# Attention phases: value bias folded into the output bias, values copied out by ScalarE, unit weight applied in the normalising product

### What does this kernel compute?

```python
def attention(n_query, kv, Wq, Wk, Wv, Wo, bq, bk, bv, bo):      # per sequence and unit, 16 heads of 16
    q, k, v = n_query @ Wq + bq, kv @ Wk + bk, kv @ Wv + bv
    p = softmax(q @ k.T / sqrt(16))
    return (p @ v) @ Wo + bo

x = x + attention(layernorm(x), ctx, ...)            # first cross-attention
x = x + experts(layernorm(x))                        # top 2 of 8 experts, and a shared one
x = x + attention(layernorm(x), ctx, ...)            # second cross-attention
z  = layernorm(x)                                    # last layer
n1 = ln(z, ln1_g, ln1_b)
unit_probs = softmax(mean(n1, axis=1) @ mha_rw + mha_rb)          # 2 weights per sequence
x4 = z + sum over units u of attention_u(n1, n1, ...) * unit_probs[u]
x  = x4 + experts(ln(x4, ln2_g, ln2_b))              # top 2 of 8
```

### What does the change do?

- The bias of the values is no longer added where they leave PSUM. Rows of the softmax sum to one, so it is carried as `bv @ Wo` into the output bias: at the start of each attention phase TensorE makes that product with four float32 matmuls per unit, and VectorE adds it to `bo`.
- The values (fills 8 and 9, 128x512 each) are copied to `v_aug` by ScalarE instead of VectorE; they get a semaphore of their own, `v_freed`.
- In `mha` the unit's weight is multiplied into `o_tok` (a scalar_tensor_tensor in place of a tensor_tensor). The bias is weighted by ScalarE (two 128x256 activations per sequence, both units at once, `bo_scaled`) and added to the residual by GpSimd (two 128x256 additions per sequence). What VectorE does behind the output projection is one addition of PSUM and residual, instead of a bias addition and a scalar_tensor_tensor.
- The copy of the weights to `p_use` is done earlier in the step. The cross-attentions keep their `y_bias` addition.

```diff
-        bv = sb("bv", [P, U, 2, D], F32)
+        bv = sb("bv", [P, U, KC], F32)
+        bo_scaled = sb("bo_scaled", [P, U, D], F32)

+        def freed(m, k, c=0):       # fills 8 and 9 (values) are counted by v_freed, the others by fill_freed
+            f = fidx(m, k) + c
+            upto = [(FILLS0 + FILLS1)[q % FPB] in (8, 9) for q in range(f + 1)]
+            return (v_freed, sum(upto)) if upto and upto[-1] else (fill_freed, len(upto) - sum(upto))

# TensorE, once at the start of each attention phase
+                pe.wait_ge(b_loaded, B_IN)
+                for u in range(U):
+                    for z, half in enumerate((whi, wlo)):
+                        for kc in range(KC):
+                            last = pe.matmul(X[:, u * D:(u + 1) * D], bv[:, u, kc:kc + 1].to_broadcast([P, P]), half[:, u, 3, kc, :].bitcast(F32),
+                                             start=(z == 0 and kc == 0), stop=(z == 1 and kc == KC - 1))
+                last.then_inc(bo_ready, 1)
+                pe.wait_ge(bo_done, 1)
# TensorE, weigh(i)
-                    wait(pe, y_bias_done, ub(1, i - 1))
+                    wait(pe, y_bias_done if U == 1 else y_done, ub(1, i - 1))

# ScalarE
+                def values_out(m, k):
+                    if not ug_valid(m):
+                        return
+                    b = 2 * (k - 8)
+                    wait(act, fill_ready, fl(m, k))
+                    if m >= 2:
+                        wait(act, pv_done, ub(1, 4 * m - 6 + b))
+                    act.activation(v_aug[:, m % 2, b:b + 2, :, 0:HD], R[fidx(m, k) % FPB % 2][:, :].rearrange("p (b h d) -> p b h d", b=2, h=H),
+                                   ACT.Copy).then_inc(v_freed, 1)
...
+                        if U == 2 and j == 3 and ub_valid(i - 1) and (i - 1) // G % U == 0:
+                            e = i - 1
+                            wait(act, p_copied, gr(3, e // G))
+                            for u in range(U):
+                                wait(act, x_biased, U * (G * (e // (U * G)) + e % G) - U + u + 1)
+                                act.activation(bo_scaled[:, u, :], bo[:, u, :], ACT.Identity, scale=p_use[:, e % G, u:u + 1]).then_inc(bias_scaled, 1)
...
+                        if r == 0 and j == 0 and v_late:
+                            values_out(m - 1, 9)
+                        if r == 3 and j == v_slot(m):
+                            values_out(m, 8)
+                        if r == 3 and j == 3 and not v_late:
+                            values_out(m, 9)

# VectorE
+                dve.wait_ge(bo_ready, 1)
+                dve.tensor_tensor(bo[:, :, :].rearrange("p u n -> p (u n)"), X[:, 0:U * D], bo[:, :, :].rearrange("p u n -> p (u n)"), ALU.add).then_inc(bo_done, 1)
+                dve.wait_ge(bo_done, 1)
...
-                        dve.tensor_tensor(v_aug[:, m % 2, b:b + 2, :, 0:HD], r[:, :].rearrange("p (b h d) -> p b h d", b=2, h=H),
-                                          bv[:, u, :, :].rearrange("p b (h d) -> p b h d", h=H), ALU.add).then_inc(fill_freed, 1)
...
+                        if U == 2 and j == 1 and ub_valid(i - 1) and (i - 1) % (U * G) == 0:
+                            wait(dve, p_copied, gr(3, (i - 1) // G, -1))
+                            wait(dve, o_tok_done, ub(1, i - 1))
+                            wait(dve, bias_scaled, U * G * ((i - 1) // (U * G)))
+                            dve.tensor_copy(p_use[:, :, :], p_new[:, :, :]).then_inc(p_copied, 1)
...
-                                dve.tensor_tensor(o_tok[:, :, :], xv[:, :, 0:HD], o_rec[:, :].rearrange("p (h o) -> p h o", o=1).to_broadcast([P, H, HD]),
-                                                  ALU.mult).then_inc(o_tok_done, 1)
+                                rec = o_rec[:, :].rearrange("p (h o) -> p h o", o=1).to_broadcast([P, H, HD])
+                                if U == 1:
+                                    dve.tensor_tensor(o_tok[:, :, :], xv[:, :, 0:HD], rec, ALU.mult).then_inc(o_tok_done, 1)
+                                else:
+                                    if u == 0 and b == 0:
+                                        wait(dve, p_copied, gr(3, d // G))
+                                    dve.scalar_tensor_tensor(o_tok[:, :, :], xv[:, :, 0:HD], p_use[:, b, u:u + 1], rec, ALU.mult, ALU.mult).then_inc(o_tok_done, 1)
...
-                                wait(dve, y_done, ub(1, d))
-                                dve.tensor_tensor(y_bias[:, :], y_psum, bo[:, u, :], ALU.add).then_inc(y_bias_done, 1)
-                            if j == 3 and U == 2:
-                                ... (copy of p_new to p_use, waits)
-                                out = x_res[:, b, :] if u == 0 else y_out[:, b % 2, :]
-                                dve.scalar_tensor_tensor(out, y_bias[:, :], p_use[:, b, u:u + 1], x_res[:, b, :], ALU.mult, ALU.add).then_inc(y_done, 1)
+                                if U == 1:
+                                    wait(dve, y_done, ub(1, d))
+                                    dve.tensor_tensor(y_bias[:, :], y_psum, bo[:, u, :], ALU.add).then_inc(y_bias_done, 1)
+                                elif u == 0:
+                                    wait(dve, x_biased, U * (G * (d // (U * G)) + b + 1))
+                                    dve.tensor_tensor(x_res[:, b, :], y_psum, x_res[:, b, :], ALU.add).then_inc(y_done, 1)
+                                else:
+                                    wait(dve, y_stored[b % 2], 16 * (2 * (d // 8) + b // 2))
+                                    wait(dve, y_done, ub(1, d - 3))
+                                    dve.tensor_tensor(y_out[:, b % 2, :], y_psum, x_res[:, b, :], ALU.add).then_inc(y_done, 1)

# GpSimd, in program(i), ahead of nT_lo and of the parts of the maxima
+                    if U == 2 and ub_valid(i - 2) and (i - 2) // G % U == 0:
+                        d = i - 2
+                        n = U * (G * (d // (U * G)) + d % G)
+                        wait(pool, xr_loaded[d % G], gr(16, d // G))
+                        for u in range(U):
+                            wait_apart(pool, bias_scaled, n + u + 1, pool_passed)
+                            wait(pool, x_biased, n + u)
+                            pool.tensor_tensor(x_res[:, d % G, :], x_res[:, d % G, :], bo_scaled[:, u, :], ALU.add).then_inc(x_biased, 1)

# inputs
-                ... f"{name}_bv": bv, ...
+                ... f"{name}_bv": column(bv), ...
```

More of the change, by code:

```diff
@@ L190, in attention_phase @@
         z_ready, z_stored = sem("z_ready"), sem("z_stored")
-        fill_ready, fill_freed = sem("fill_ready"), sem("fill_freed")
+        fill_ready, fill_freed, v_freed = sem("fill_ready"), sem("fill_freed"), sem("v_freed")
+        bo_ready, bo_done = sem("bo_ready"), sem("bo_done")
         xT_hi_done, xT_lo_done = sem("xT_hi_done"), sem("xT_lo_done")
@@ L203, in attention_phase @@
         sp_passed, pe_passed, dve_passed, pool_passed = sem("sp_passed"), sem("pe_passed"), sem("dve_passed"), sem("pool_passed")
+        x_biased, bias_scaled = sem("x_biased"), sem("bias_scaled")
+        bo_scaled = sb("bo_scaled", [P, U, D], F32)
         mean_done, gate_done, rt_done, rt_exp_done, p_copied = sem("mean_done"), sem("gate_done"), sem("rt_done"), sem("rt_exp_done"), sem("p_copied")
@@ L242, in _ @@
                     sp.dma_start(bk[:, u, :], w["bk"]).then_inc(b_loaded, 16)
-                    sp.dma_start(bv[:, u, :, :], w["bv"].rearrange("(a b n) -> a b n", a=1, b=1).to_broadcast([P, 2, D])).then_inc(b_loaded, 16)
+                    sp.dma_start(bv[:, u, :], w["bv"]).then_inc(b_loaded, 16)
                     sp.dma_start(bo[:, u, :], w["bo"].rearrange("(a n) -> a n", a=1).to_broadcast([P, D])).then_inc(b_loaded, 16)
@@ L342, in fill @@
                     back = 1 if (U == 2 and f % FPB == 0) else 2
-                    wait(pe, fill_freed, fl(m, k, -back))
+                    wait(pe, *freed(m, k, -back))
                     if k in (0, 1):
@@ L351, in fill @@
                         if t == 0 and U == 1:
-                            wait(pe, fill_freed, fl(m, 1))
+                            wait(pe, *freed(m, 1))
                         else:
@@ L399, in weigh @@
                     wait(pe, o_un_done, ub(1, i))
-                    wait(pe, fill_freed, fl(m, 8 + b // 2))
+                    wait(pe, *freed(m, 8 + b // 2))
                     wait(pe, exp_done, ub(4, i, 4))
-                    wait(pe, y_bias_done, ub(1, i - 1))
+                    wait(pe, y_bias_done if U == 1 else y_done, ub(1, i - 1))
                     for h in range(H):
@@ L483, in fill_out @@
                         else:
-                            wait(act, fill_freed, fl(m, k))
+                            wait(act, *freed(m, k))
                             act.activation(nT_hi[:, k, :], nT[:, k, :], ACT.Copy).then_inc(xT_hi_done, 1)
@@ L649, in fill_out @@
```

(23 more changed lines are left out.)

### Where does the old version spend its time?

One profiled execution on the slowest core, in us unless ns is written; L12 is line 12 of the kernel. 1 busy time (PEld: TensorE's weight loads), 2 busy tenths in 40 slices (PEclk: granted clock), 3 DMA queues, 4 the chain that ended last, 5 costly groups with the idle time before them and its releaser, 6 DMA issues. The chain is left out here.

```text
span 3902.3 us, 99119 instructions
## 1 busy us (share of the span) xinstructions
PE 3243.2 (83%) x32004; PEld 2838.7 (73%) x32005; DVE 2508.0 (64%) x5692; ACT 1675.5 (43%) x3522; POOL 1567.9 (40%) x3040
## 2 busy tenths in 40 slices
PE   5999955699899992888885688888888982879999
PEld 4777745599799992667774577777777772879998
DVE  5888768544344443777774578787777776844444
ACT  3666621133333331555554355555555550023333
POOL 3554544264333325666662334343434336001110
PEclk8999975699999996999998799999999995589999
DMA  5677645254222225888874455555555543423332
GB/s 136 176 180 179 165 133 163 72 114 106 70 75 75 75 70 140 190 188 194 192 178 108 97 129 134 129 133 134 131 131 128 134 124 120 136 75 95 94 94 83
DMA packets 711487, 495.70 MB, mean 127 GB/s; under 512 B 85081, under 2 KB 690137, under 8 KB 711145
## 3 DMA queue, kind: packets, MB, share of 16 engines
q1 hardware_dynamic: 674969, 438.57, 42.9%
q0 software_dynamic: 36176, 52.66, 5.3%
HBM read 192.79 MB, written 93.46 MB: 73 GB/s over the span
## 5 line engine op out<-in xcount | busy, mean ns | idle before, releaser
L1565 DVE TENSOR_TENSOR experts_xT_lo<-experts_PX,experts_xT_hi 128x256 fp32r<-128x256 f32 x264 | 112.1, 425 | 477.6 <-ACT experts_xT_hi L1547 477.6
L1542 ACT ACTIVATE experts_hid<-experts_PH 128x512 f32<-128x512 f32 x264 | 157.8, 598 | 558.4 <-PE experts_PH L1502 558.4
L522 ACT ACTIVATE mha_probs<-mha_ST 128x512 f32<-128x512 f32 x512 | 297.6, 589 | 204.2 <-PE mha_ST L392 202.1
L682 DVE TENSOR_REDUCE xattn_nmax<-xattn_S 128x4 f32<-128x512 f32 x512 | 346.3, 680 | 19.2 <-PE xattn_S L380 18.8
L522 ACT ACTIVATE xattn_probs<-xattn_ST 128x512 f32<-128x512 f32 x512 | 297.0, 589 | 142.3 <-PE xattn_ST L392 141.9
L682 DVE TENSOR_REDUCE mha_nmax<-mha_S 128x4 f32<-128x512 f32 x512 | 346.3, 681 | 12.1 <-PE mha_S L380 11.8
L1526 PE MATMUL experts_PY<-experts_wd_hi,experts_hT_hi 128*128 x1056 | 319.2, 302 | 0.2
L1526 PE MATMUL experts_PY<-experts_wd_lo,experts_hT_hi 128*128 x1056 | 297.8, 282 | 0.0
L1526 PE MATMUL experts_PY<-experts_wd_hi,experts_hT_lo 128*128 x1056 | 297.3, 282 | 0.0
L380 PE MATMUL mha_S<-mha_ks,mha_qs 96*128 96x128 bf16 x2048 | 209.7, 227 | 25.3 <-DMA mha_ks<-mha_k_parts 21.8
L392 PE MATMUL xattn_ST<-xattn_qs,xattn_ks 99*128 99x128 bf16 x2048 | 204.6, 224 | 17.9 <-DMA xattn_qs<-xattn_mT 17.2
(11 more groups left out here) (300 smaller groups left out, 10329.8 us busy)
## 6 DMA issues: line engine op xcount, KB each, us to landing
xattn_qs<-xattn_q_parts SPq DMA_DIRECT2D x384, 128.0 KB, 2.5
xattn_ks<-xattn_k_parts SPq DMA_DIRECT2D x384, 128.0 KB, 2.5
mha_qs<-mha_q_parts SPq DMA_DIRECT2D x384, 128.0 KB, 2.5
mha_ks<-mha_k_parts SPq DMA_DIRECT2D x384, 128.0 KB, 2.6
expert_rows_scratch<-experts_y_out SPq DMA_DIRECT2D x136, 128.0 KB, 1.8
xattn_ctx_in<-in_ctx SPq DMA_DIRECT2D x32, 512.0 KB, 5.7
x_scratch<-xattn_y_out SPq DMA_DIRECT2D x128, 128.0 KB, 2.3
route_x_in<-x_scratch SPq DMA_DIRECT2D x32, 512.0 KB, 4.6
```

The source lines that it names most:

```text
L522: act.activation(probs[:, i % 2, HB * j:HB * j + HB, :].rearrange("p h q -> p (h q)"), ST[j % 2][:, :], ACT.Exp, scale=float(HD) ** -0.5). ...
L682: dve.tensor_reduce(nmax[:, i % 2, HB * j:HB * j + HB], S[j % 2][:, :, :], AX.X, ALU.max, negate=True).then_inc(max_done, 1)
L1542: act.activation(hid[:, i % 2, :], PH[i % 2][:, :], ACT.Gelu).then_inc(gelu_done, 1)
L1565: dve.tensor_tensor(xT_lo[:, k, :, :].rearrange("p c t -> p (c t)"), PX[k][:, 0:D], xT_hi[:, k, :, :].rearrange("p c t -> p (c t)"), ALU.s ...
```

### What were the times without the change?

| | value |
|---|---|
| time, median of 3 | 3897.64 us (3893.57 to 3907.82) |
| the profiled execution's own time, its span | 3904.01 us, 3902.3 us |
| busy over the span | PE 83%, DVE 64%, ACT 43%, POOL 40% |
| 60 to 450 us (`xattn0`), busy of 390 us | PE 358.73, DVE 314.35, ACT 244.66, POOL 199.71, PE clock 0.99 |
| 1600 to 2050 us (`xattn1`), busy of 450 us | PE 378.45, DVE 352.90, ACT 243.13, POOL 304.89, PE clock 0.94 |
| 2200 to 3100 us (`mha`), busy of 900 us | PE 796.17, DVE 697.60, ACT 489.88, POOL 371.09, PE clock 0.94 |

### What did the forecast say?

The prediction took TensorE to bound all three attention phases, its missing time mostly waits for VectorE. Its terms, -50 (mha) - 13 (second cross-attention) - 5 (first) + 8 (starts), summed to -60 us, so 3838 us, range 3798 to 3880.

### What happened to the run time?

Faster: a run takes 0.82% less time than it did.

| | before | changed |
|---|---|---|
| median of 8 | 3905.20 us | 3869.78 us (3865.84 to 3887.12) |
| ratio, 95% interval | | 0.9918 (0.9901 to 0.9935) |
| profiled execution, its span | 3902.3 us | 3873.1 us |

The change is worth 32 us by the ratio, 29 us between the two profiled executions. Each attention phase ends with its last `y_out`, so the traces can be cut there; these are single executions, and eight executions of the changed kernel lay up to 21 us apart. The second cross-attention is counted from the conversion of its weights, what lies before that is the first expert layer.

A forecast was written before the change was run, and what follows sets the result against it.

The forecast's parts named there:

- is never idle before those two, it is simply late with queued work: mha: TensorE waits for VectorE, 52.6 us for the output's low part and 19.7 us for the normalised output, because VectorE is late.
- the 50 us counted on it: mha: of the 86 us that TensorE waits for VectorE over the whole phase, 50 us were expected back.
- What bounds the phase: All three attention phases: TensorE bounds them but is not full; in mha it is busy 796 of 900 us.
- VectorE's load: mha: the change takes net about 103 of 698 us of VectorE's work per 900 us, nearly 1 us per step.
- Second cross-attention: Only the value copy leaves VectorE; 13 of 26 us of low-part waits come back, nothing of 37.7 us for split maxima.
- First cross-attention: This phase was forecast to give 5 us back.
- Starts: Three phase starts add 16 matmuls, three additions and hand-overs, an estimated 8 us more.
- The way to a slower kernel: ScalarE's copies delay exponentials and high part by 0.6 us every second step: 38 us more, with starts 3944 us; slower 0.08.
- the 33 us forecast: ScalarE in mha: some 33 us of copies and as many small scalings per 900 us, staying near 61% busy.

### Why the direction was right and the size twice too large

The forecast was 3838 us, 60 us less, in the range 3798 to 3880. The kernel took 3869.8 us and the ratio 0.9918 (0.9901 to 0.9935) makes it 32 us less. The gain is in mha, the last attention phase: 31.9 us between the two profiled executions, where 50 us had been counted for TensorE's waits for VectorE. It came mainly from two things: TensorE no longer waits for the normalised output (19.7 us in 900 us before, 0.9 us after), and the same matmuls took 10.3 us less busy time at a higher granted clock, which the forecast had not counted.

- **What failed: the sentence that VectorE "is never idle before those two, it is simply late with queued work", and the 50 us counted on it.** "Those two" are the instructions that make the normalised output and its low part. TensorE waited 60.3 us for the low part of the output and 21.2 us for the normalised output in all of mha. The second wait went away as thought. The first went only to 55.8 us, although VectorE had been relieved, so the two waits gave back some 25 us. The main cause is one place further up VectorE's queue: once in eight steps it stood at the layer-norm statistics until the single input buffer had been stored as z and loaded again, 26.6 us in 900 us before (13 times 2.0 us) and 36.7 us after the change (14 times 2.6 us). The low part comes behind the statistics in order, and this one wait per eight steps was 33.9 of the 52.6 us that TensorE waited for the low part in 900 us. A VectorE with less to do only arrives earlier at that wait. With a second input buffer, loaded earlier, and nothing else changed the wait for the low part fell from 52.6 to 26.9 us in 900 us and the kernel to 3860.9 us (ratio 0.9904, 0.9870 to 0.9938), as much as the whole change brought; with the change and the buffer it took 3824.4 us (0.9804, 0.9773 to 0.9834). The change shortens eight steps of mha by 1.82 us without the buffer and by 1.83 us with it: the reload did not hide a gain of the change, it was a part of the wait that the change could not reach.
- **The rest of that wait was not all the relieved work either.** The short waits for the low part, under 1 us each, were 18.7 us in 900 us before and 15.5 us with the change. They fell at one step in eight, from 12.4 to 8.8 us, and only where ScalarE copies the values. At another step 6.4 us stayed 6.4 us. What VectorE does there ahead of the low part is a maximum, which the change leaves to it; that this is what those waits come down to was not tested.
- **What bounds the phase: right.** TensorE was busy for 923.5 of 1048.7 us of mha before and for 913.1 of 1018.8 us after. Of the 31.9 us that mha gained, 19.5 us are less idle time of TensorE, 10.3 us are the same 11524 matmuls in less busy time at a granted clock of 0.96 instead of 0.94, and 2 us lie ahead of its first scores. The forecast had no term for the clock; without it the miss would have been larger, so a third of what came was luck. After a stall of 2.29 us the granted clock was 0.61 over the next 4.4 us. That long waits between bursts of matmuls send the array back to its lower clock is what the Trainium skill says in "TensorE: Matmul & The Clock Gate", section "HAM oscillation"; the trace agrees with its direction, and with the second buffer, which removes the stalls at the reload, the clock in mha was 0.98 without the change and 0.99 with it.
- **VectorE's load: right in kind, too large.** 103 us per 900 us, so about 120 us over the phase, were to go; its busy time in mha went from 803.4 to 712.0 us, 91.3 us less. Some 18 us of the difference are instructions that did not change and took longer beside GpSimd, which now adds the bias (734 ns each). The small product for the router rose from 160 to 357 ns; 14 of its 32 ran into such an addition and ended about 0.02 us behind it. The normalisation of the input rose from 420 to 546 ns; 16 of its 64 ran into another instruction of GpSimd, the low part of the keys, and ended 0.15 us behind it. With the additions left out and the weighting as before, 2 of 64 did.
- **Which part brought it.** With the folded bias alone the kernel took 3898.2 us (0.9981, 0.9964 to 0.9998). With the fold and the value copies on ScalarE it took 3881.7 us (0.9942, 0.9924 to 0.9961), with the fold and the new weighting 3884.0 us (0.9945, 0.9924 to 0.9966). On top of the fold the copies shortened mha by 16.4 us, the weighting by 10.5 us and both together by 25.5 us in one profiled execution each; which is the larger is not told from the scatter. The weighting removes the wait for the normalised output (20.3 us in mha where it is left as before); the copies shorten a wait for the low part and, of their 16.4 us, 10.0 us are TensorE's busy time, 923.9 to 913.9 us. Why the clock rises with the copies on ScalarE is open.
- **Second cross-attention: 13 us forecast, 7.3 us measured.** But all the kernels with the folded bias had 7 to 11 us there, those with VectorE still copying the values too (635.7 and 636.6 us, against 644.5 before). So the reason given, less work for VectorE, is not what did it. What in the fold did is open: the gathers of this phase start later (GpSimd now waits for the folded bias first) and the first of its steps come closer together, but no run separates that.
- **First cross-attention: -5 us forecast, +8.0 us measured.** TensorE's four waits for VectorE there went only from 34.6 to 33.4 us. From its first scores to its last output the phase took 6.5 us longer, and 5.9 us of that are busy time of TensorE for the same 5762 matmuls (444.2 and 450.1 us); its waits for the split maximum's DMA rose from 3.2 to 6.1 us. The first output came at 93.2 instead of 90.7 us. The medians of the four steps of a group are 5.56, 8.54, 8.65 and 7.36 us before and 5.58, 8.54, 8.68 and 7.53 us after. The last of them moves with the value copies: 7.49 to 7.53 us in the three kernels where ScalarE makes them, 7.36 to 7.38 us in the four where VectorE does. Over 16 groups that makes 2 to 3 us, an estimate. The phase ended at 546.0 to 550.2 us in the kernels with the fold, so about 4 us are sure, and the rest of the 8 us is not told from the scatter between executions.
- **Starts: 8 us forecast, less measured.** The product and its addition took 3.8 and 0.42 us in the second cross-attention, and its first scores came 71.2 instead of 68.3 us after the conversion of the weights. In the first cross-attention they came 1.5 us later. In mha the first scores came 2.1 us sooner after the last output of the phase before; why is open.
- **The way to a slower kernel, ScalarE's copies ahead of exponentials:** the 38 us of it did not come. In mha ScalarE went from 489.9 to 567.7 us busy in 900 us, and its idle time ahead of the exponentials fell from 175.0 to 76.2 us, of which 51.1 us now lie ahead of the copies: these filled time in which it waited for TensorE anyway. The scalings of the bias took 50.7 us, more than the 33 us forecast. In the first cross-attention each of the copies (598 ns) stood straight ahead of an exponential, and the 2 to 3 us above are this cost in small, if the order is what makes it; the runs show only that it goes with the copies.

### What carries over to other kernels?

When an engine's wait names an instruction that was itself never idle, look at what stood before that instruction in its queue: if the queue was blocked by something that the change does not touch, a DMA into a single buffer here, relieving the engine does not shorten the wait. Split a wait by its length and by its place in the loop before pricing it. Here the waits of up to 4 us once in eight steps were the blocked queue. The waits of about 1 us or less were of several kinds: those for the normalised output went when VectorE had less to do, and of those for the low part most did not. And with a matmul-bound phase, price a stall at its idle time plus the low clock after it.

### What did the runs show of the hardware beyond that?

VectorE's weighted addition before the change read two tensors from SBUF and took between 483 and 1446 ns; the plain addition in its place reads one of them from PSUM and never took more than 426 ns. The first fence is of before, the second of the changed kernel: durations are least, median and longest.

```profile
L724 DVE SCALAR_TENSOR_TENSOR mha_y_out<-mha_y_bias,mha_p_use,mha_x_res x64: 483/489/1446, 2264.2 to 3238.9; 128x256 f32<-128x256 f32 x64
```

```profile
L763 DVE TENSOR_TENSOR mha_y_out<-mha_PO,mha_x_res x64: 411/416/426, 2263.3 to 3208.5; 128x256 f32<-128x256 f32 x64
```

In the timeline of before, a long one began while an instruction of GpSimd ran and ended 0.29 us behind it.

```profile
2614.44 1.26 POOL L820 TENSOR_TENSOR mha_nT_lo<-mha_nT,mha_nT_hi 128x512 fp32r<-128x512 f32 x1 [0.21 <-ACT mha_nT_hi L486]
...
2614.67 1.32 DVE L724 SCALAR_TENSOR_TENSOR mha_y_out<-mha_y_bias,mha_p_use,mha_x_res 128x256 f32<-128x256 f32 x1
```

The Trainium skill, "SBUF — State Buffer", section "SBUF: two separate sides", says that an instruction of VectorE with two inputs in SBUF and one of GpSimd that reads SBUF share a port pair that only one of them holds at a time, and that the other waits for the whole instruction. The trace agrees with it here. Of the 52 weighted additions into `mha_y_out` from 2200 to 3100 us, 26 took over 600 ns, and each of these 26 ended 0.28 us behind a 128x512 instruction of GpSimd (`mha_nT_lo` or `mha_k_parts`). In the changed kernel the same two instructions of GpSimd ran beside additions that read one tensor from SBUF, and none of these was longer. So part of what the change took off VectorE was waiting for GpSimd.
